# The ends of the two layers: projection bias by TensorE, update and last copy of p in halves, last normalisation ahead of the last expert's sum

## The chip, the cores and the metric

The kernel runs on the 8 cores of one Trainium2 chip, in one launch. Each core works alone on its own part of the data; no core waits for another. The time is device microseconds of the slowest core, as a median over runs. On every core five engines run side by side, each with a queue of its own in program order: TensorE (PE) for matrix products, VectorE (DVE), ScalarE (ACT), GpSimd (POOL), and SyncE (SP), which only issues transfers here. They wait for each other through semaphores. Results of matrix products land in PSUM, here eight banks of 128 x 512 fp32.

## The reference, cut to what matters

Two layers follow each other. Each takes the normalised input xn and does

```python
x = x + s * g            # s: attention + projection, g: silu of a mixture of experts
xn = _layernorm(x)
```

Layer 0 works on `(4, 512, 128)`: block-causal attention with 16 heads of width 8, then `out @ proj_w.T + proj_b`, and 8 experts of which 2 count for a token. Layer 1 works on the same 4 sequences of 512 tokens: full attention with 16 heads of width 64 and a relative bias, a projection without a bias, and a router that picks 3 of 15 experts, with a shared one beside them. The gate is `silu(y) = y * (1 + tanh(y/2)) / 2`, so the kernel forms `th = tanh(acc/2)`, then `(th + 1) * acc`, then `0.5 * s` times that, and adds it to x.

## The kernel before, in words

**Work of a core.** A core holds 512 tokens of one sequence in layer 0 (NT = 4 tiles of 128 tokens) and finishes 256 of them in layer 1 (NO = 2 tiles). Every layer is one block of the program: five instruction streams written out by hand, one for each engine. A block ends when all five streams have ended; then the next block begins.

**Layer 0.** `attention0` goes through 4 groups of 4 heads, `experts0` through 8 experts, two in each group, woven into one order. After the loops stand, on TensorE: `tensor_turned` (transposes of the last group's output), `tensor_down` of expert 7 (L700), `tensor_turn` (transposes of z0 into bank 0, L794), `tensor_out` (the projection into bank 1, L800) and `keep_busy` with BUSY[2] = 9 products of a zero tile whose results nobody reads (L124). On VectorE: the last normalisation, `vector_accumulate` of expert 7 (L714, one instruction a tile), the gate (L738), the sum of projection and bias into `s` (L990), `u_gated` (L744), and x (L747). On ScalarE: the copy of bank 0 into `zts` (L1073), and the tanh (L733).

**Layer 1.** `attention1` works on 16 steps t (pairs of heads times two halves of the keys). In each, ScalarE forms p32 = exp (L1282) and its fp16 part ph (L1288), another engine the rest pl = p32 - ph (L1295), and TensorE weights the values with both (`tensor_weighted`, L1319, L1321, L1323: 24 products of 128 x 65 or less, 12 for each of the two heads j). At the last step t = 15 the rest is formed by two engines: head 0 by GpSimd (L1295), head 1 by VectorE (`vector_low`, L1303). `experts1` works on experts in pairs; the last is pair 7: `tensor_down` (L1394), `vector_accumulate` (L1408, 4 instructions, a wait between the second and the third).

After the loops TensorE has: a part of the projection (L1516), `tensor_down(7)`, `tensor_weighted(15)`, `tensor_out(5, 7)` (L1516), `tensor_turn(7)` (the transposes of the last two heads, L1504), and `tensor_out(7, 8)` (L1516), the last product. VectorE has `vector_low`, `vector_accumulate(7)`, `vector_normalise(7)` (L1329, L1331), the gate (L738), `u_gated` (L744) and the sum into `own` (L747). ScalarE has the last copies of p, the two relus of pair 7 (L1386), the tanh (L733) and the copy of the last transposes into `zts` (L1736). SyncE then stores `own`.

What sets the order is the code as it is written: each engine carries out its stream as it stands, and semaphores alone couple them.

Of the kernel before, what the change touches and what calls it, by code (L numbers as in the profile page):

```python
# [13 lines left out]
P = 128  # L14
# [3 lines left out]
ALU = mybir.AluOpType  # L18
# [9 lines left out]
H = 16  # L28
# [14 lines left out]
BUSY = (14, 4, 9, 13, 2, 11)  # L43
# [539 lines left out]
def experts0(nc, m, xh, xl, w, gu_split, cw, acc, bank, route, maxima_taken,  # L583
# [121 lines left out]
    def vector_accumulate(dve, e):  # L705
# [19 lines left out]
def update(nc, m, tag, nt, x, s, acc, s_ready, acc_ready):  # L725
# [4 lines left out]

    def scalar(act):
        acc_ready(act)
        nc.scalar.activation(th[:], acc[:], ACT.Tanh, scale=0.5).then_inc(sem["th_ready"], 1)  # L733

    def vector_gate(dve):
        acc_ready(dve)
        dve.wait_ge(sem["th_ready"], 1)
        nc.vector.scalar_tensor_tensor(th[:], th[:], 1.0, acc[:], ALU.add, ALU.mult  # L738
                                       ).then_inc(sem["gate_ready"], 1)

    def vector(dve):
        dve.wait_ge(sem["gate_ready"], 1)
# [10 lines left out]
def layer0(nc, m, k, x, w, loaded, later, const_parts):  # L753
# [3 lines left out]
    with ExitStack() as ctx:  # L757
# [11 lines left out]
        s = m.sb("s0", [P, NT, C])  # L769
# [11 lines left out]
        upd = update(nc, m, "u0", NT, x[:], s[:], acc, lambda eng: eng.wait_ge(g["s_ready"], 1),  # L781
                     lambda eng: eng.wait_ge(moe["accumulated"], E0))
        zt, proj_out = bank[:, 0, :], bank[:, 1, :].rearrange("p (t c) -> p t c", c=C)
        block = ctx.enter_context(nc.Block())
# [127 lines left out]
        def _(dve):  # L912
# [51 lines left out]
            for quad in range(0, NG0 + 2):  # L964
# [171 lines left out]
def attention1(nc, m, k, xh, xl, w, han, z1, bank, v_done):  # L1136
# [147 lines left out]
    def scalar_high_p(act, t):  # L1284
# [3 lines left out]
        nc.scalar.activation(ph[:, t % 2], p32[:, t % 2], ACT.Copy).then_inc(s["hi_ready"], 1)  # L1288

    def gpsimd_low(pool, t):  # L1290
# [3 lines left out]
        some = slice(0, 1 if t == H - 1 else 2)  # L1294
        nc.gpsimd.tensor_tensor(pl[:, t % 2, some], p32[:, t % 2, some], ph[:, t % 2, some],  # L1295
                                ALU.subtract).then_inc(s["lo_ready"], 1)

    def vector_low(dve):

        t, some = H - 1, slice(1, 2)  # L1300
        dve.wait_ge(s["hi_ready"], t + 1)
# [795 lines left out]
```

## Time and profile before

| | us |
| --- | --- |
| median of 3 runs | 196.91 |
| the 3 runs | 194.98, 196.91, 197.77 |
| the profiled execution | 195.06 |
| its span, on the slowest core (core 1) | 193.3 |
| spans of the other cores | 191.5 to 193.1 |
| TensorE busy in the span | 180.5 (93%) |
| VectorE busy | 136.1 (70%) |
| ScalarE busy | 117.9 (61%) |
| GpSimd busy | 102.9 (53%) |

The span runs from the first to the last instruction of a core. The profiled execution took 1.8 us more than the longest span. Layer 0 ends at 101.1 us of core 1's span and layer 1's last addition starts at 190.57 us; what follows it is the store of the output. Busy shares are means over the whole span and say little of the two ends, so those are read instruction by instruction.

### The profile page before, as it was taken

What the parts mean: (1) busy time and instruction counts of PE and PEld (TensorE: products, weight loads), DVE (VectorE), ACT (ScalarE), POOL (GpSimd) and SP (SyncE); (2) the same over time, 40 slices, a digit from 0 to 9 for tenths busy, and PEclk for the clock granted to TensorE, in tenths of its full rate; (3) what the DMA queues carried; (4) which work ended last, traced back from release to release, by engine and by line L of the source; (5) the groups of instructions that cost most, each with busy time, mean ns of one, the idle gap of its engine ahead of it and who ended that gap; (6) DMA issues with size and microseconds to landing.
All of it is one profiled execution on the core that took longest, in us unless ns stands there. A gap on an engine that the chain in (4) does not pass through costs nothing. (4 is left out here: it accounts for less than half of the span.)

```text
span 193.3 us, 4539 instructions; the slowest of 8 cores (191.5 to 193.3 us)
## 1 busy us (share of the span) xinstructions
PE 180.5 (93%) x1766; PEld 107.6 (56%) x1766; DVE 136.1 (70%) x299; ACT 117.9 (61%) x201; POOL 102.9 (53%) x123
## 2 busy tenths in 40 slices
PE   7599999999999999999879789999999999999992
PEld 2145334437637456555645335677776677778881
DVE  0567898999999999674576589684847566471352
ACT  2245343977976977778220347868595959556640
POOL 8383220485986994999404010674554545485630
PEclk9999999999999999999999999999999999999998
DMA  6881699900212301001004910000000000000000
GB/s 138 213 317 26 92 219 212 238 3 20 80 46 71 78 20 41 20 24 41 5 0 110 381 52 3 0 5 0 3 0 3 0 5 0 3 0 3 0 3 27
DMA packets 11348, 12.11 MB, mean 63 GB/s; under 512 B 632, under 2 KB 9128, under 8 KB 11200
## 3 DMA queue, kind: packets, MB, share of 16 engines
q1 hardware_dynamic: 11184, 11.55, 22.3%
q10 hardware_dynamic: 144, 0.28, 0.5%
q8 instruction: 14, 0.23, 0.5%
q14 instruction: 6, 0.05, 0.1%
HBM read 11.66 MB, written 0.17 MB: 61 GB/s over the span
## 5 line engine op out<-in xcount | busy, mean ns | idle before, releaser
L1295 POOL TENSOR_TENSOR a_pl<-a_p,a_ph 128x1024 f16<-128x1024 f32 (+1 forms) x16 | 33.6, 2100 | 33.5 <-ACT a_ph L1288 33.5
L1282 ACT ACTIVATE a_p<-bank 128x1024 f32<-128x1024 f32 x16 | 16.3, 1022 | 15.3 <-PE bank L1273 13.2
L124 PE MATMUL bank<-idle 128*128 128x512 f16 x79 | 21.7, 399 | 4.1 <-DVE n_var L149 2.0
L673 POOL TENSOR_TENSOR e_hid<-e_th,e_up 128x512 f32<-128x512 f32 x15 | 20.1, 1337 | 8.0 <-issue 3.8
L531 ACT ACTIVATE a_pt<-bank 128x1024 f32<-128x1024 f32 (+2 forms) x24 | 21.2, 882 | 3.2 <-PE bank L518 3.2
L477 DVE TENSOR_REDUCE a_top<-bank 128x2 f16<-128x384 f32 (+2 forms) x24 | 19.1, 824 | 1.4 <-PE bank L450 0.9
L1230 DVE TENSOR_REDUCE a_mx<-bank 128x2 f16<-128x1024 f32 x16 | 19.6, 1222 | 0.3 <-PE bank L1219 0.3
L1288 ACT ACTIVATE a_ph<-a_p 128x1024 f16<-128x1024 f32 x16 | 16.9, 1057 | 0.3
L700 PE MATMUL bank<-w_down,e_hid 128*128 128x128 f32 x128 | 16.3, 281 | 0.0
L613 POOL TENSOR_TENSOR w_gul<-w_gu,w_guh 128x512 f16<-128x512 f32 x8 | 10.6, 1322 | 10.4 <-ACT w_guh L609 10.4
L124 PEld LDWEIGHTS bank<-idle 128*128 128x128 f16 x79 | 7.9, 103 | 14.0 <-issue 6.3
L700 PEld LDWEIGHTS bank<-w_down,e_hid 128*128 128x128 f32 x128 | 14.9, 191 | 1.1 <-issue 0.9
L1408 DVE SCALAR_TENSOR_TENSOR acc<-bank,cw,acc 128x128 f32<-128x128 f32 x32 | 9.8, 347 | 8.1 <-PE bank L1394 7.9
L665 DVE SCALAR_TENSOR_TENSOR e_th<-e_th,e_gate 128x512 f32<-128x512 f32 x16 | 13.1, 832 | 2.6 <-ACT e_th L655 2.6
L648 ACT ACTIVATE e_up<-bank,e_upb 128x512 f32<-128x512 f32 x16 | 11.0, 689 | 6.3 <-PE bank L117 6.3
L660 POOL TENSOR_SCALAR e_up<-e_up 128x512 f32<-128x512 f32 x16 | 10.1, 630 | 8.9 <-ACT e_up L648 7.9
L1246 DVE CAST a_negs<-bank 128x256 f16<-128x256 f32 x8 | 3.4, 425 | 15.8 <-PE bank L1238 15.8
L1321 PE MATMUL bank<-v_parts,a_ph 128*128 128x64 f16 x128 | 13.4, 195 | 0.0
L1319 PE MATMUL bank<-v_parts,a_pl 128*128 128x65 f16 x128 | 13.4, 193 | 0.0
L1323 PE MATMUL bank<-v_parts,a_ph 128*128 128x65 f16 x128 | 13.4, 192 | 0.0
L639 DVE TENSOR_SCALAR e_gate<-bank,more 128x512 f32<-128x512 f32 x16 | 11.9, 742 | 1.7 <-PE bank L117 1.6
L1319 PEld LDWEIGHTS bank<-v_parts,a_pl 128*128 128x128 f16 x128 | 11.9, 96 | 0.8 <-POOL a_pl L1295 0.2
(204 smaller groups left out, 480.9 us busy)
## 6 DMA issues: line engine op xcount, KB each, us to landing
han<-rb_scratch SPq DMA_DIRECT2D x3, 1024.0 KB, 13.3
w_gu<-in_gu SPq DMA_DIRECT2D x8, 256.0 KB, 7.7
w_e<-in_e SPq DMA_DIRECT2D x4, 512.0 KB, 8.1
w_late<-in_late SPq DMA_DIRECT2D x16, 96.0 KB, 2.0
w_down<-in_down SPq DMA_DIRECT2D x1, 1024.0 KB, 10.6
more<-in_more SPq DMA_DIRECT2D x1, 553.0 KB, 7.1
w_proj<-in_proj SPq DMA_DIRECT2D x1, 512.0 KB, 9.3
first<-in_first ACTq DMA_DIRECT2D x1, 269.5 KB, 5.6
```

Source lines behind the costliest of these rows:

```text
L124: nc.tensor.matmul(out, idle[:, 0:P], idle[:], start=True, stop=True)
L477: ins = nc.vector.reduce_max(top[:, g % 2, i, 64 * pair:64 * pair + 64:32], smax[:, :, at:at + SEEN[i]], AXX)
L531: nc.scalar.activation(pt[:, c % 3, 2 * pair:2 * pair + 2, 0:w], st[:, :, 0:w], ACT.Exp, scale=scale).then_inc(s["exp_done"], 1)
L673: nc.gpsimd.tensor_tensor(hid[:, u % 4, :], th[:, u % 3, :], up[:, u % 3, :], ALU.mult).then_inc(s["hid_done"], 1)
L700: ins = nc.tensor.matmul(out[:, i * C:(i + 1) * C], hid[:, (2 * e + half) % 4, i * P:(i + 1) * P], w["down"][:, e, half, :], start=half == ...
L1230: nc.vector.reduce_max(mx[:, p % 2, i, 0:P:D1], smax[:], AXX).then_inc(s["max_taken"], 1)
L1282: nc.scalar.activation(p32[:, t % 2], st[:], ACT.Exp).then_inc(s["exp_done"], 1)
L1288: nc.scalar.activation(ph[:, t % 2], p32[:, t % 2], ACT.Copy).then_inc(s["hi_ready"], 1)
L1295: nc.gpsimd.tensor_tensor(pl[:, t % 2, some], p32[:, t % 2, some], ph[:, t % 2, some], ALU.subtract).then_inc(s["lo_ready"], 1)
L1319: nc.tensor.matmul(ob, pl[:, t % 2, j, cols], v1[:, ch, 2 * p + j, 0:DV], start=(ch, j, i) == (0, 0, 0), stop=False)
L1321: nc.tensor.matmul(ob[:, 0:D1], ph[:, t % 2, j, cols], v1[:, ch, 2 * p + j, DV:], start=False, stop=False)
L1323: ins = nc.tensor.matmul(ob, ph[:, t % 2, j, cols], v1[:, ch, 2 * p + j, 0:DV], start=False, stop=(ch, j, i) == (NT - 1, 1, NO - 1))
```

## The change

In **layer 0** the projection's bias is no longer added by VectorE. `tensor_out` first issues four fp32 products of the identity with the bias tile into bank 1, ahead of its wait for `zts`, and the projection accumulates onto them. The sum into `s` and the tile itself are gone; `u_gated` reads bank 1. The last expert's sum signals once after two tiles and once after four, and the tanh and the gate run in two halves, each behind its own signal. The idle products after the projection are 6 instead of 9.

In **layer 1** the last step's fp16 copy of p is made in two halves, one for each head; VectorE forms both rests, and GpSimd none of step 15. TensorE weights head 0 as soon as its rest is there, and `tensor_weighted(15)` stands ahead of `tensor_down(7)`; `tensor_turn(7)` stands ahead of `tensor_out(5, 7)`. VectorE normalises ahead of the last expert sum, ScalarE copies the last transposes ahead of the tanh. The tanh and the gate are in halves here too, but both halves wait for the whole sum.

```diff
-BUSY = (14, 4, 9, 13, 2, 11)
+BUSY = (14, 4, 6, 13, 2, 11)
...
+            if e == E0 - 1 and t == NT // 2 - 1:
+                ins.then_inc(s["accumulated"], 1)
         ins.then_inc(s["accumulated"], 1)
...
+    parts = [slice(0, nt // 2), slice(nt // 2, nt)]
+
     def scalar(act):
-        acc_ready(act)
-        nc.scalar.activation(th[:], acc[:], ACT.Tanh, scale=0.5).then_inc(sem["th_ready"], 1)
+        for i, some in enumerate(parts):
+            acc_ready(act, i)
+            nc.scalar.activation(th[:, some], acc[:, some], ACT.Tanh, scale=0.5
+                                 ).then_inc(sem["th_ready"], 1)
 
     def vector_gate(dve):
-        acc_ready(dve)
-        dve.wait_ge(sem["th_ready"], 1)
-        nc.vector.scalar_tensor_tensor(th[:], th[:], 1.0, acc[:], ALU.add, ALU.mult
-                                       ).then_inc(sem["gate_ready"], 1)
+        for i, some in enumerate(parts):
+            acc_ready(dve, i)
+            dve.wait_ge(sem["th_ready"], i + 1)
+            nc.vector.scalar_tensor_tensor(th[:, some], th[:, some], 1.0, acc[:, some], ALU.add,
+                                           ALU.mult).then_inc(sem["gate_ready"], 1)
...
         def tensor_out(pe):
+            for t in range(NT):
+                nc.tensor.matmul(proj_out[:, t, :], k["id"], w["proj0_b"], start=t == 0,
+                                 stop=False)
             pe.wait_ge(g["zts_ready"], 1)
             for t in range(NT):
                 ins = nc.tensor.matmul(proj_out[:, t, :], zts[:, t * P:(t + 1) * P], w["proj0"],
-                                       start=True, stop=True)
+                                       start=False, stop=t == NT - 1)
...
-            dve.wait_ge(g["out_ready"], 1)
-            nc.vector.tensor_tensor(s[:], proj_out, w["proj0_b"].unsqueeze(1).to_broadcast(
-                [P, NT, C]), ALU.add).then_inc(g["s_ready"], 1)
             upd["vector"](dve)
...
-        nc.scalar.activation(ph[:, t % 2], p32[:, t % 2], ACT.Copy).then_inc(s["hi_ready"], 1)
+        if t < H - 1:
+            nc.scalar.activation(ph[:, t % 2], p32[:, t % 2], ACT.Copy).then_inc(s["hi_ready"], 1)
+        else:
+            for j in range(2):
+                nc.scalar.activation(ph[:, t % 2, j], p32[:, t % 2, j], ACT.Copy
+                                     ).then_inc(s["hi_ready"], 1)
...
-        t, some = H - 1, slice(1, 2)
-        dve.wait_ge(s["hi_ready"], t + 1)
+        t = H - 1
         dve.wait_ge(s["pv_done"], t - 1)
-        nc.vector.tensor_tensor(pl[:, t % 2, some], p32[:, t % 2, some], ph[:, t % 2, some],
-                                ALU.subtract).then_inc(s["lo_last"], 1)
+        for j in range(2):
+            dve.wait_ge(s["hi_ready"], t + 1 + j)
+            nc.vector.tensor_tensor(pl[:, t % 2, j], p32[:, t % 2, j], ph[:, t % 2, j],
+                                    ALU.subtract).then_inc(s["lo_last"], 1)
...
-        pe.wait_ge(s["lo_ready"], t + 1)
-        if t == H - 1:
-            pe.wait_ge(s["lo_last"], 1)
+        if t < H - 1:
+            pe.wait_ge(s["lo_ready"], t + 1)
...
         for j in range(2):
+            if t == H - 1:
+                pe.wait_ge(s["lo_last"], j + 1)
...
+            att["tensor_weighted"](pe, H - 1)
             moe["tensor_down"](pe, NK - 1)
-            att["tensor_weighted"](pe, H - 1)
+            tensor_turn(pe, NK - 1)
             tensor_out(pe, NK - 3, NK - 1)
-            tensor_turn(pe, NK - 1)
             tensor_out(pe, NK - 1, NK)
...
+            att["vector_normalise"](dve, NK - 1)
             moe["vector_accumulate"](dve, NK - 1, link)
-            att["vector_normalise"](dve, NK - 1)
             upd["vector_gate"](dve)
...
+            scalar_turned(act, NK - 1)
             upd["scalar"](act)
-            scalar_turned(act, NK - 1)
```

How the streams then stand is shown at three places. The first is VectorE at the end of layer 0, from the last expert's sum on; in brackets stand the semaphores that an instruction waits for (`th_ready`: the tanh; `out_ready`: the projection). Before:

```order
L714 SCALAR_TENSOR_TENSOR acc<-bank,cw,acc 128x128 [waits e0_accumulated,g0_cw_ready,e0_down_done]
L714 SCALAR_TENSOR_TENSOR acc<-bank,cw,acc 128x128 x3
L738 SCALAR_TENSOR_TENSOR u_th<-u_th,acc 128x512 [waits u0_th_ready,e0_accumulated]
L990 TENSOR_TENSOR s<-bank,more 128x512 [waits l0_out_ready]
L744 SCALAR_TENSOR_TENSOR u_gated<-s,u_th 128x512 [waits l0_s_ready,u0_gate_ready]
L747 TENSOR_TENSOR x<-x,u_gated 128x512 [waits u0_gated]
```

After the change (L745, L751 and L754 are L738, L744 and L747 of before):

```order
L714 SCALAR_TENSOR_TENSOR acc<-bank,cw,acc 128x128 [waits e0_accumulated,g0_cw_ready,e0_down_done]
L714 SCALAR_TENSOR_TENSOR acc<-bank,cw,acc 128x128 x3
L745 SCALAR_TENSOR_TENSOR u_th<-u_th,acc 128x256 [waits u0_th_ready,e0_accumulated] x2
L751 SCALAR_TENSOR_TENSOR u_gated<-bank,u_th 128x512 [waits l0_out_ready,u0_gate_ready]
L754 TENSOR_TENSOR x<-x,u_gated 128x512 [waits u0_gated]
```

The sum into `s` is gone, and `u_gated` itself waits for the projection.

The second place is TensorE at the end of layer 1, from the last expert's product on, before (the products of `tensor_weighted` repeat in threes):

```order
L1516 MATMUL bank<-w_proj,zts 128x128 x3
L1394 MATMUL bank<-w_e,e_hid 128x128 [waits e1_hid_done]
L1394 MATMUL bank<-w_e,e_hid 128x128 x3
L1319 MATMUL bank<-v_parts,a_pl 128x65 [waits a1_lo_last,a1_lo_ready]
L1321 MATMUL bank<-v_parts,a_ph 128x64
L1323 MATMUL bank<-v_parts,a_ph 128x65
...
L1516 MATMUL bank<-w_proj,zts 128x128 [waits l1_zts_ready]
L1516 MATMUL bank<-w_proj,zts 128x128 x3
L1504 MATMUL bank<-first,z 128x128 [waits a1_row_kept,l1_zts_ready,a1_q_done,a1_o_taken]
L1504 MATMUL bank<-first,z 128x128
L1516 MATMUL bank<-w_proj,zts 128x128 [waits l1_zts_ready]
```

After the change (L1331 to L1335 are L1319 to L1323, L1406 is L1394, L1528 is L1516 and L1516 is L1504):

```order
L1331 MATMUL bank<-v_parts,a_pl 128x65 [waits a1_lo_last]
...
L1331 MATMUL bank<-v_parts,a_pl 128x65 [waits a1_lo_last]
...
L1406 MATMUL bank<-w_e,e_hid 128x128 [waits e1_hid_done]
L1406 MATMUL bank<-w_e,e_hid 128x128 x3
L1516 MATMUL bank<-first,z 128x128 [waits a1_row_kept,l1_zts_ready,a1_q_done,a1_o_taken]
L1516 MATMUL bank<-first,z 128x128
L1528 MATMUL bank<-w_proj,zts 128x128 [waits l1_zts_ready]
L1528 MATMUL bank<-w_proj,zts 128x128 x3
```

The weighting comes first, in two parts with a wait each, then the expert's product, then the transposes, then both parts of the projection.

The third place is VectorE at the end of layer 1, before:

```order
L1303 TENSOR_TENSOR a_pl<-a_p,a_ph 128x512 [waits a1_pv_done,a1_hi_ready]
L1408 SCALAR_TENSOR_TENSOR acc<-bank,cw,acc 128x128 [waits e1_accumulated,e1_down_done]
L1408 SCALAR_TENSOR_TENSOR acc<-bank,cw,acc 128x128
L1408 SCALAR_TENSOR_TENSOR acc<-bank,cw,acc 128x128 [waits l1_chain]
L1329 RECIPROCAL a_r<-bank 128x4 [waits a1_pv_done]
L1331 TENSOR_TENSOR z<-bank,a_r 128x2x2x64 [waits a1_r_ready]
L738 SCALAR_TENSOR_TENSOR u_th<-u_th,acc 128x256 [waits u1_th_ready,e1_accumulated]
```

After the change (L1314 is L1303, L1341 and L1343 are L1329 and L1331, L1420 is L1408):

```order
L1314 TENSOR_TENSOR a_pl<-a_p,a_ph 128x512 [waits a1_hi_ready,a1_pv_done]
L1314 TENSOR_TENSOR a_pl<-a_p,a_ph 128x512 [waits a1_hi_ready]
L1341 RECIPROCAL a_r<-bank 128x4 [waits a1_pv_done]
L1343 TENSOR_TENSOR z<-bank,a_r 128x2x2x64 [waits a1_r_ready]
L1420 SCALAR_TENSOR_TENSOR acc<-bank,cw,acc 128x128 [waits e1_accumulated,e1_down_done]
L1420 SCALAR_TENSOR_TENSOR acc<-bank,cw,acc 128x128 [waits l1_chain]
L745 SCALAR_TENSOR_TENSOR u_th<-u_th,acc 128x128 [waits u1_th_ready,e1_accumulated] x2
```

A second rest has come in, and the two instructions of the normalisation stand ahead of the four of the sum.

## Rows read from the trace of the kernel before

**Rows 1.** Timeline, VectorE, end of layer 0 (start us, us, engine line op tiles, idle before).
```profile
96.06 1.12 DVE L714 SCALAR_TENSOR_TENSOR acc<-bank,cw,acc 128x128 f32<-128x128 f32 x4 [1.20 <-PE bank L700]
97.96 0.69 DVE L738 SCALAR_TENSOR_TENSOR u_th<-u_th,acc 128x512 f32<-128x512 f32 x1 [0.77 <-ACT u_th L733]
98.57 0.68 DVE L990 TENSOR_TENSOR s<-bank,more 128x512 f32<-128x512 f32 x1
99.36 0.69 DVE L744 SCALAR_TENSOR_TENSOR u_gated<-s,u_th 128x512 f32<-128x512 f32 x1
```

**Rows 2.** Timeline, TensorE, end of layer 0 and begin of layer 1.
```profile
94.08 1.95 PE L700 MATMUL bank<-w_down,e_hid 128*128 128x128 f32 x16
95.86 0.60 PE L794 MATMUL bank<-first,z 128*128 128x128 f32 x4
97.15 1.16 PE L800 MATMUL bank<-more,zts 128*128 128x128 f32 x8 [0.69 <-ACT zts L1073]
98.14 2.11 PE L124 MATMUL bank<-idle 128*128 128x512 f16 x9
101.11 2.96 PE L124 MATMUL bank<-idle 128*128 128x512 f16 x13 [0.86 <-PEq L757]
104.47 0.49 PE L181 MATMUL bank<-more,n_xn 128*128 128x128 f32 x2 [0.40 <-DVE n_xn L154]
```

**Rows 3.** Timeline, ScalarE, end of layer 0.
```profile
96.50 0.60 ACT L1073 ACTIVATE zts<-bank 128x512 f32<-128x512 f32 x1 [2.47 <-PE bank L794]
97.22 0.63 ACT L733 ACTIVATE u_th<-acc 128x512 f32<-128x512 f32 x1
```

**Rows 4.** Timeline, TensorE, end of layer 1.
```profile
183.84 1.13 PE L1516 MATMUL bank<-w_proj,zts 128*128 128x128 f32 x8
185.30 1.16 PE L1394 MATMUL bank<-w_e,e_hid 128*128 128x128 f32 x8 [0.32 <-ACT e_hid L1386]
186.31 0.20 PE L1319 MATMUL bank<-v_parts,a_pl 128*128 128x65 f16 x1
...
187.06 1.13 PE L1516 MATMUL bank<-w_proj,zts 128*128 128x128 f32 x8
188.35 0.44 PE L1504 MATMUL bank<-first,z 128*128 128x128 f32 x2 [0.15 <-DVE z L1331]
189.26 0.71 PE L1516 MATMUL bank<-w_proj,zts 128*128 128x128 f32 x4 [0.47 <-ACT zts L1736]
```

**Rows 5.** Timeline, VectorE, end of layer 1.
```profile
184.55 0.69 DVE L1303 TENSOR_TENSOR a_pl<-a_p,a_ph 128x512 f16<-128x512 f32 x1 [2.95 <-ACT a_ph L1288]
186.49 1.25 DVE L1408 SCALAR_TENSOR_TENSOR acc<-bank,cw,acc 128x128 f32<-128x128 f32 x4 [1.25 <-PE bank L1394]
187.66 0.17 DVE L1329 RECIPROCAL a_r<-bank 128x4 f32<-128x4 f32 x1
187.87 0.42 DVE L1331 TENSOR_TENSOR z<-bank,a_r 128x256 f32<-128x256 f32 x1
...
190.11 0.42 DVE L744 SCALAR_TENSOR_TENSOR u_gated<-bank,u_th 128x256 f32<-128x256 f32 x1 [1.38 <-PE bank L1516]
```

**Rows 6.** Timeline, ScalarE, end of layer 1.
```profile
183.46 1.06 ACT L1288 ACTIVATE a_ph<-a_p 128x1024 f16<-128x1024 f32 x1
184.40 0.84 ACT L1386 ACTIVATE e_hid<-bank,more 128x256 f32<-128x256 f32 x2
187.78 0.42 ACT L733 ACTIVATE u_th<-acc 128x256 f32<-128x256 f32 x1 [2.54 <-DVE acc L1408]
```

**Rows 7.** Timeline, GpSimd, end of layer 1.
```profile
184.59 1.66 POOL L1295 TENSOR_TENSOR a_pl<-a_p,a_ph 128x512 f16<-128x512 f32 x1 [1.56 <-ACT a_ph L1288]
```

**Rows 8.** Windows, core 1: us, busy time of each engine, granted clock, DMA share, GB/s.
```profile
98.00:104.00 6.00, 5.14 (x25) 2.12 (x24) 4.25 (x14) 0.00 (x0) 1.14 (x2) 1.00 0.08 10
```

**Rows 9.** The same view, core 2, early in layer 0, and its timeline of TensorE there.
```profile
16.00:17.00 1.00, 1.00 (x3) 0.15 (x1) 0.38 (x2) 0.54 (x1) 0.00 (x0) 0.50 0.00 0
...
16.21 1.06 PE L124 MATMUL bank<-idle 128*128 128x512 f16 x2
```

More of the change, by code:

```diff
@@ L729, in update @@
     sem = m.sems(tag, "th_ready gate_ready gated x_ready")
+    parts = [slice(0, nt // 2), slice(nt // 2, nt)]
     def scalar(act):
-        acc_ready(act)
-        nc.scalar.activation(th[:], acc[:], ACT.Tanh, scale=0.5).then_inc(sem["th_ready"], 1)
+        for i, some in enumerate(parts):
+            acc_ready(act, i)
+            nc.scalar.activation(th[:, some], acc[:, some], ACT.Tanh, scale=0.5
+                                 ).then_inc(sem["th_ready"], 1)
     def vector_gate(dve):
-        acc_ready(dve)
-        dve.wait_ge(sem["th_ready"], 1)
-        nc.vector.scalar_tensor_tensor(th[:], th[:], 1.0, acc[:], ALU.add, ALU.mult
-                                       ).then_inc(sem["gate_ready"], 1)
+        for i, some in enumerate(parts):
[3 more added lines that the diff above has]
+                                           ALU.mult).then_inc(sem["gate_ready"], 1)
     def vector(dve):
-        dve.wait_ge(sem["gate_ready"], 1)
+        dve.wait_ge(sem["gate_ready"], 2)
         s_ready(dve)
@@ L768, in layer0 @@
         zts = m.sb("zts0", [P, S])
-        s = m.sb("s0", [P, NT, C])
         g = m.sems("l0", "chain idle_ready row0_ready preset glob_ready zt_ready zts_ready out_ready s_ready")
@@ L780, in layer0 @@
                        lambda pe: pe.wait_ge(att["exp_done"], STEPS))
-        upd = update(nc, m, "u0", NT, x[:], s[:], acc, lambda eng: eng.wait_ge(g["s_ready"], 1),
-                     lambda eng: eng.wait_ge(moe["accumulated"], E0))
         zt, proj_out = bank[:, 0, :], bank[:, 1, :].rearrange("p (t c) -> p t c", c=C)
+        upd = update(nc, m, "u0", NT, x[:], proj_out, acc, lambda eng: eng.wait_ge(g["out_ready"], 1),
+                     lambda eng, i: eng.wait_ge(moe["accumulated"], E0 - 1 + (i + 1)))
         block = ctx.enter_context(nc.Block())
@@ L1293, in gpsimd_low @@
             pool.wait_ge(s["pv_done"], t - 1)
-        some = slice(0, 1 if t == H - 1 else 2)
-        nc.gpsimd.tensor_tensor(pl[:, t % 2, some], p32[:, t % 2, some], ph[:, t % 2, some],
+        nc.gpsimd.tensor_tensor(pl[:, t % 2], p32[:, t % 2], ph[:, t % 2],
                                 ALU.subtract).then_inc(s["lo_ready"], 1)
     def vector_low(dve):
-        t, some = H - 1, slice(1, 2)
-        dve.wait_ge(s["hi_ready"], t + 1)
+        t = H - 1
         dve.wait_ge(s["pv_done"], t - 1)
-        nc.vector.tensor_tensor(pl[:, t % 2, some], p32[:, t % 2, some], ph[:, t % 2, some],
-                                ALU.subtract).then_inc(s["lo_last"], 1)
+        for j in range(2):
+            dve.wait_ge(s["hi_ready"], t + 1 + j)
+            nc.vector.tensor_tensor(pl[:, t % 2, j], p32[:, t % 2, j], ph[:, t % 2, j],
+                                    ALU.subtract).then_inc(s["lo_last"], 1)
     def tensor_weighted(pe, t):
         p, u = divmod(t, 2)
-        pe.wait_ge(s["lo_ready"], t + 1)
-        if t == H - 1:
-            pe.wait_ge(s["lo_last"], 1)
+        if t < H - 1:
+            pe.wait_ge(s["lo_ready"], t + 1)
         v_done(pe, t)
@@ L1464, in layer1 @@
                      lambda eng: eng.wait_ge(g["out_ready"], NO),
-                     lambda eng: eng.wait_ge(moe["accumulated"], NK))
+                     lambda eng, i: eng.wait_ge(moe["accumulated"], NK))
         def values(u):
@@ L1816, in low @@
             def low(p, u):
-                if 0 <= p < NK:
+                if 0 <= p < NK and 2 * p + u < H - 1:
                     att["gpsimd_low"](pool, 2 * p + u)
```

## The prediction

> **What bounds the kernel now.** I read the page's busy shares first (TensorE 93%), then, since the edit touches two short stretches only, the timeline of each engine there, and the chain of waits through layer 1's end. TensorE's 93% says nothing here: both ends are chains in which the engines hand over to one another.
>
> At the end of **layer 0** VectorE carries the chain. Its sum of the last expert ends at 97.18, ScalarE's tanh runs 97.22 to 97.85, then VectorE does gate, bias sum, `u_gated` and x without a pause, starting at 97.96, 98.57 and 99.36, with x 0.73 behind that [rows 1, 3]. TensorE's projection ends at 98.31 [rows 2], before the bias sum starts at 98.57: it isn't waited for.
>
> At the end of **layer 1** the weighting of step 15 starts at 186.31 [rows 4]. Two things release it at once: GpSimd's half of the rest, done at 184.59 + 1.66 = 186.25 [rows 7], and TensorE itself, which came through `tensor_down` only then. The weighted products issue until 187.06, but VectorE sits in the four sums until about 187.7 and normalises then, 187.87 to 188.29 [rows 5]; transposes at 188.35, copy, last product at 189.26, `u_gated` at 190.11 [rows 4, 5]. The tanh (187.78 to 188.20) [rows 6] and the gate are done long before. So before, the path is sum, normalisation, transposes, copy, projection.
>
> **Steps of size used below.** In an unbroken run an fp32 product of 128x128 takes two records of 0.111 us (16 records from 94.08 to 95.86), the transposes one; behind an idle stretch eight records take 0.99 (97.15 to 98.14), 0.10 more [rows 2]. A result is there about 0.17 after the last issue (94.08 + 1.95 = 96.03 against 95.86). From the last product's end (189.26 + 0.71 = 189.97) VectorE needs 0.14 to start [rows 4, 5], of which I take 0.12 for a modelled end. Elsewhere a hand-over takes 0.03 to 0.05. ScalarE's next instruction starts 0.12 before the end of the one ahead (183.46 + 1.06 against 184.40) [rows 6], VectorE's 0.08 (97.96 + 0.69 against 98.57) [rows 1]. By size: tanh 0.63 for 512 columns and 0.42 for 256, so 0.31 for 128 [rows 3, 6]; VectorE 0.69 and 0.42, so 0.29 [rows 1, 5].
>
> **Layer 0, part by part.** TensorE: the transposes start at 95.86 as before and issue until 96.30. The four bias products are 8 records, 0.89, to 97.19. They fill the 0.69 us idle ahead of the projection [rows 2], which so far starts at 97.15 behind ScalarE's copy (96.50 to 97.10) [rows 3]. So it starts 0.04 late, but without the idle start's 0.10: issue ends at 98.08, the result is there at 98.25, and `u_gated` may start at 98.37. Other end for the bias: if none of it hides (a start behind 97.15, 0.89 later), `u_gated` comes at 99.26. I take the hidden value, since the bias products wait for nothing that isn't there at 96.30.
> The gate: half a sum is ready at 96.06 + 0.56 + 0.03 = 96.65, but ScalarE is in its copy until 97.10. First tanh half 96.98 to 97.40, second 97.28 to 97.70 (the whole sum is ready at 97.18). VectorE's halves: 97.43 to 97.85, 97.77 to 98.19; `u_gated` could start at 98.23. The projection's 98.37 is later and decides. Removing the bias sum thus exposes a wait for TensorE of some 0.15. Gain: 99.36 - 98.37 = **0.99 us**, bounds 0.10 (above) and 1.13 (gate alone).
> The 6 idle products end at 98.08 + 6 x 0.215 + 0.17 = 99.54, x at 98.37 + 0.73 + 0.69 = 99.79, so they don't hold up the layer's end; 9 of them would, by 0.4. TensorE's gap to layer 1 is about 0.6, before 0.86 [rows 2]. ScalarE, GpSimd and SyncE have nothing left there. The loads of layer 1 are issued when it starts, and move along.
>
> **Layer 1.** ScalarE's copy of p, 1.06, becomes two of about 0.63 (the tanh's time for that shape), 183.46 to 184.09 and 183.97 to 184.60; the relus shift by 0.08, and `hid` is ready at 185.32 instead of 185.24 [rows 6]. VectorE's rests of 0.69: 184.12 to 184.81, 184.73 to 185.42. TensorE is free at 183.84 + 0.89 = 184.73 [rows 4]. Head 0 is weighted at 184.85, 12 products in half of 0.75 (186.31 to 187.06), to 185.22; head 1 at 185.46, to 185.83. GpSimd's 1.66 us is gone from the path: this start is 0.85 earlier than 186.31. The bound for the VectorE rest is the row of 0.69 and the 1.66 of the same shape on GpSimd beside it; GpSimd is idle now, so 0.69.
> `tensor_down(7)` is the price: its operands are ready at 185.32, but it now stands behind a wait for `lo_last` and starts at 185.83, not 185.30. Queued behind it are the last sum, tanh and gate. Its 8 records issue until 186.72, the sum starts at 185.83 + 0.89 + 0.17 + 0.02 = 186.91 instead of 186.49 and ends at 188.16.
> Before that VectorE normalises: reciprocal at 186.02, z 186.23 to 186.65 [rows 5]. Transposes at 186.72 (behind `tensor_down`), copy until about 187.6, under `tensor_out(5, 7)` (186.94 to 187.83), last product issued until 188.27, `u_gated` possible at 188.56.
> Now the **other chain is last**: sum 188.16, tanh halves 188.19 to 188.50 and 188.38 to 188.69, gate halves 188.53 and 188.72 to 189.01, `u_gated` at **189.05** against 190.11: gain **1.06 us**. Halving buys nothing here, since both halves wait for the whole sum: unsplit, 0.42 + 0.42 and two hand-overs give 189.06. Bounds: 0.45, if the halves don't overlap (0.35 later, from 0.31 and 0.29 each, twice, against their overlap) and `tensor_down` starts after an idle stretch and one hand-over more (0.25); and 1.55, if the copies cost the chain nothing and the projection's 188.56 decides.
> Here a rule speaks against the edit. The Trainium skill, "VectorE: DVE Perf Modes", section on the TRN2 errata, says that each instruction of VectorE and ScalarE with a source in SBUF pays a fixed latency, so that small tiles pay it once each, and advises tiles of 512 or more; the halves have 128. By its figures (224 cycles plus columns at 1.2 GHz, 151 plus columns at 0.96) a half costs 0.29 and 0.29, an estimate that agrees with the sizes above, and paid in full each time the layer's gain would be near 0.7. The rows show the next instruction starting before the last one's end, so I stay at 1.06.
>
> **Sum.** 0.99 + 1.06 = 2.05, say 2.0 us, 1.0%. The profiled execution took 195.06 (span 193.3 and 1.8 around it): it would take 193.1. The runs shown are 194.98, 196.91 and 197.77, with 195.06 a fourth; their median, 196.91, would give 194.9. The spread, mostly not in the two ends, is wider than the gain. I take the mean of the four, 196.2, less 2.0: **194.2 us**.
>
> **Rivals.**
> *The bias doesn't hide.* Bank 1's products issue late, or the projection behind them. For it: TensorE has only 0.85 between 96.30 and 97.15 for 0.89 of work. Against: it waits for nothing. Gain of layer 0 down to 0.1 to 0.4: 195.0.
> *The delayed expert product eats the gain of layer 1.* The stall for head 1's rest grows if VectorE's rests or ScalarE's copies take longer than their rows. Gain 0.45 to 0.6: 194.7.
> *Nothing comes of it that can be measured*, as the runs' spread of 2.8 us covers it: 195.5 to 196.9.
> *Slower: TensorE's clock falls at the layers' border.* The 3 idle products fewer leave less activity there. Core 2 early in layer 0 shows the price: clock 0.50, which is 1.2 GHz, and two idle products in 1.06, some 0.43 each against 0.215 [rows 2, 9]. At the low level layer 1's 13 idle products would take 5.6 instead of 2.96, end near 105.7, and hold up the transposes, due at 104.47 - 0.99 = 103.48, by 2.2 us; those are 8 products, 16 records of 0.11 at the high level, so 1.8 more. With 4.0 lost and 2.0 gained: 198.2. It decides from some 2 us lost, which is the idle products alone at the low level. Against it: the clock is 1.00 from 98 to 104 with a gap of 0.86 [rows 8, 2], and the gap gets shorter. The Trainium skill, "TensorE: Matmul & The Clock Gate", Part 1, has an idle TensorE fall to half rate; by that rule a shorter gap speaks against this rival too.
>
> **How the numbers follow.** Forecast 0.66, bias exposed 0.10, expert product 0.12, nothing measurable 0.09, clock 0.03. Range: forecast 194.2 with the bounds of its two terms (1.55 + 1.13 = 2.7 to 1.3 gained) and the base between the runs of 195.0 and 197.8, where a median of a few runs rarely sits at an end: **192.7 to 196.2**; that takes in the second and third rivals. Two per cent (3.9 us) is about what a measurement of this kernel can tell from no change. Faster by more asks twice the gain, or a lucky pair of medians: 0.06. Slower by more needs the clock: 0.02. Within: 0.92.
>
> **What would show it.** In layer 0: `u_gated` starts right behind the projection, 2.2 to 2.4 us after the start of the last expert's sum (before 3.3), with 8 records of bias between transposes and projection and no idle of 0.69 there. In layer 1: `u_gated` starts 5.6 us after the last copy of p starts (before 6.65), released by the gate and not the projection; VectorE idle between z and the sum for about 0.25; a stall of TensorE of about 0.25 between the two heads; no GpSimd at step 15. Granted clock 1.00 across the border. Wrong if `u_gated` of layer 1 still waits for the last product, if the halves take over 0.35 apiece end to end, or if layer 1 from its start to step 15 is longer by more than 0.2.

## The result and the profile after

| | before | changed |
| --- | --- | --- |
| median, us | 196.09 (20 runs) | 193.94 (20 runs) |
| lowest, us | 194.42 | 192.66 |
| ratio, 95% interval | | 0.9895 (0.9869 to 0.9921) |
| profiled execution, us | 195.06 | 195.16 |
| longest and shortest span of a core, us | 193.3, 191.5 | 193.3, 189.6 |

The changed kernel is 1.05% faster, with its interval 0.8% to 1.3%, or 1.6 to 2.6 us, which is a change below the bound of 2%. The forecast was 194.2 us and 2.0 us of gain. One run of the 20 of each kernel took over 20 us more than the others (218.9 and 216.65; in the changed kernel's, four cores were at a mean clock of 0.84 to 0.85), and doesn't count in the ratio.

The two profiled executions took the same time, and this must be read first. Core 4 of the changed kernel has a span of 193.3 us at a mean clock of 0.982, while the seven others have 189.6 to 190.8. So the changed kernel's ends are read on core 1, which was at full clock. The columns are as before: start, duration, engine, line, operation, tiles, idle time ahead of it.

Layer 0's end, VectorE, with layer 1's first instruction (L745, L751 answer to L738, L744 of [rows 1]):

```profile
94.11 1.13 DVE L714 SCALAR_TENSOR_TENSOR acc<-bank,cw,acc 128x128 f32<-128x128 f32 x4 [1.21 <-PE bank L700]
95.56 0.76 DVE L745 SCALAR_TENSOR_TENSOR u_th<-u_th,acc 128x256 f32<-128x256 f32 x2 [0.32 <-ACT u_th L738]
96.47 0.69 DVE L751 SCALAR_TENSOR_TENSOR u_gated<-bank,u_th 128x512 f32<-128x512 f32 x1
97.19 0.69 DVE L754 TENSOR_TENSOR x<-x,u_gated 128x512 f32<-128x512 f32 x1
98.21 0.87 DVE L144 BATCH_NORM_STATS2 n_stats<-x 128x6 f32<-128x128 f32 x4 [0.33 <-PEq L764]
```

TensorE beside it:

```profile
93.91 0.60 PE L800 MATMUL bank<-first,z 128*128 128x128 f32 x4
94.35 1.06 PE L805 MATMUL bank<-more,first 128*128 128x128 f32 x8
95.24 1.12 PE L809 MATMUL bank<-more,zts 128*128 128x128 f32 x8
96.19 1.46 PE L124 MATMUL bank<-idle 128*128 128x512 f16 x6
98.21 2.97 PE L124 MATMUL bank<-idle 128*128 128x512 f16 x13 [0.56 <-PEq L764]
```

The eight bias records (L805) fill the gap of 0.69 us in [rows 2]; no idle time stands ahead of the projection any more. `u_gated` starts 2.36 us after the last sum starts (before 3.30), 0.11 behind the projection's end at 96.36. The second half of the gate ends at 96.32, almost at the same time; which of the two releases `u_gated` is settled by an experiment below.

Layer 1's end, VectorE, and under it ScalarE ([rows 5, 6]):

```profile
181.29 1.29 DVE L1314 TENSOR_TENSOR a_pl<-a_p,a_ph 128x512 f16<-128x512 f32 x2 [2.59 <-ACT a_ph L1298]
183.22 0.18 DVE L1341 RECIPROCAL a_r<-bank 128x4 f32<-128x4 f32 x1 [0.64 <-PE bank L1335]
183.44 0.42 DVE L1343 TENSOR_TENSOR z<-bank,a_r 128x256 f32<-128x256 f32 x1
184.20 1.25 DVE L1420 SCALAR_TENSOR_TENSOR acc<-bank,cw,acc 128x128 f32<-128x128 f32 x4 [0.33 <-PE bank L1406]
185.90 0.49 DVE L745 SCALAR_TENSOR_TENSOR u_th<-u_th,acc 128x128 f32<-128x128 f32 x2 [0.45 <-ACT u_th L738]
186.49 0.42 DVE L751 SCALAR_TENSOR_TENSOR u_gated<-bank,u_th 128x256 f32<-128x256 f32 x1
186.95 0.42 DVE L754 TENSOR_TENSOR own<-own,u_gated 128x256 f32<-128x256 f32 x1
```

```profile
180.56 1.15 ACT L1298 ACTIVATE a_ph<-a_p 128x512 f16<-128x512 f32 x2
181.60 0.84 ACT L1398 ACTIVATE e_hid<-bank,more 128x256 f32<-128x256 f32 x2
184.41 0.38 ACT L1748 ACTIVATE zts<-bank 128x256 f32<-128x256 f32 x1 [1.97 <-PE bank L1516]
185.48 0.51 ACT L738 ACTIVATE u_th<-acc 128x128 f32<-128x128 f32 x2 [0.69 <-DVE acc L1420]
```

And TensorE ([rows 4]), from the first product of head 0's weighting; the first product of head 1's is at 182.65:

```profile
182.04 0.20 PE L1331 MATMUL bank<-v_parts,a_pl 128*128 128x65 f16 x1
...
182.65 0.20 PE L1331 MATMUL bank<-v_parts,a_pl 128*128 128x65 f16 x1
...
183.02 1.13 PE L1406 MATMUL bank<-w_e,e_hid 128*128 128x128 f32 x8
184.00 0.38 PE L1516 MATMUL bank<-first,z 128*128 128x128 f32 x2
184.21 1.50 PE L1528 MATMUL bank<-w_proj,zts 128*128 128x128 f32 x12
```

The order of the two chains has turned round. The projection is done at 184.21 + 1.50 = 185.71, and `u_gated` starts at 186.49 only, behind sum, tanh and gate. From the start of the last copy of p to it are 5.93 us (before 6.65).

**A core's time, cut in five.** The marks that recur below are: VectorE's first instruction (4.2 to 6.2 us into the span, when its input lands); *front*, from there to the last expert's sum; **A**, from that sum to layer 1's first VectorE instruction; *middle*, to the last copy of p; **B**, to the end of the addition into `own`. The store follows. On each of the 8 cores of both kernels the middle is 82.35 or 82.36, A is 5.04 or 5.05 before and 4.10 changed, B 7.54 or 7.55 before and 6.81 or 6.82 changed. So the two ends give 0.95 + 0.73 = **1.68 us**, to a hundredth. Front is 89.9 on nearly all, but 91.31 on one core before and 92.86 on core 4 changed. That is where the profiled executions' difference went: core 1 of before was the slowest because its input landed late (first instruction at 6.15); core 4 of the changed kernel started 1.25 earlier and had ends shorter by 1.68, but lost 2.95 in its front. (The expectations below write B of before as 7.53, and the middle as 77.26; the traces give 7.54 and 82.35.)

These marks see the span alone. What a run takes beyond its longest span is 1.80 us in the mean of 23 runs of before and 1.87 in 20 of the changed kernel, so 0.07 of the 1.68 is given back there; no run shows why.

### The profile page after: what moved, and what is told of

Read it like the earlier page. It is cut to its first block and busy times, and to the rows that moved or that the text cites. A ratio compares the mean times of both kernels' runs of the same rounds, so it can differ in the third digit from the quotient of the medians.

```text
span 193.3 us, 4553 instructions; the slowest of 8 cores (189.6 to 193.3 us)
## 1 busy us (share of the span) xinstructions
PE 183.7 (95%) x1771; PEld 108.6 (56%) x1771; DVE 136.5 (71%) x301; ACT 118.1 (61%) x204; POOL 101.2 (52%) x122
## 5 line engine op out<-in xcount | busy, mean ns | idle before, releaser
L1305 POOL TENSOR_TENSOR a_pl<-a_p,a_ph 128x1024 f16<-128x1024 f32 x15 | 31.9, 2128 | 32.0 <-ACT a_ph L1295 32.0
L124 PE MATMUL bank<-idle 128*128 128x512 f16 x76 | 23.1, 430 | 1.9 <-POOL idle L1084 1.3
L1295 ACT ACTIVATE a_ph<-a_p 128x1024 f16<-128x1024 f32 x15 | 15.9, 1057 | 0.3
L1420 DVE SCALAR_TENSOR_TENSOR acc<-bank,cw,acc 128x128 f32<-128x128 f32 x32 | 9.8, 347 | 7.2 <-PE bank L1406 6.9
L1331 PE MATMUL bank<-v_parts,a_pl 128*128 128x65 f16 x128 | 13.5, 193 | 0.1
L1335 PE MATMUL bank<-v_parts,a_ph 128*128 128x65 f16 x128 | 13.5, 192 | 0.0
L372 ACT ACTIVATE p_signed<-bank,first 128x512 f16<-128x512 f32 x8 | 5.5, 687 | 11.6 <-PE bank L117 11.6
## 6 DMA issues: line engine op xcount, KB each, us to landing
han<-rb_scratch SPq DMA_DIRECT2D x3, 1024.0 KB, 14.1
```

Source lines behind the costliest of these rows:

```text
L124: nc.tensor.matmul(out, idle[:, 0:P], idle[:], start=True, stop=True)
L1305: nc.gpsimd.tensor_tensor(pl[:, t % 2], p32[:, t % 2], ph[:, t % 2], ALU.subtract).then_inc(s["lo_ready"], 1)
L1331: nc.tensor.matmul(ob, pl[:, t % 2, j, cols], v1[:, ch, 2 * p + j, 0:DV], start=(ch, j, i) == (0, 0, 0), stop=False)
L1335: ins = nc.tensor.matmul(ob, ph[:, t % 2, j, cols], v1[:, ch, 2 * p + j, 0:DV], start=False, stop=(ch, j, i) == (NT - 1, 1, NO - 1))
```

## The experiments

All were read by A and B, which repeat within 0.02 between cores in all kernels but one, as single times don't.

**Either end alone.** The kernels have only the edits of one layer; the other layer is the code of before.

```diff
-        upd = update(nc, m, "u1", ...)         # layer 0's edits alone
+        upd = update_whole(nc, m, "u1", ...)   # update as before, and all of layer 1
```

> Only the edits of layer 0's end (bias by TensorE, sum signalled in two, tanh and gate in halves, 6 idle products); layer 1 as before. Two stretches are read: A, from the start of the last expert's sum in layer 0 to VectorE's first instruction of layer 1 (before 5.04, changed 4.10), and B, from the start of the last copy of p to the end of the addition into own (before 7.53, changed 6.81). Theory (the gain lies in the two end paths alone and adds up): A 4.10, B 7.53, time 0.94 us or 0.5% below before. Rival (part of the 2.1 us by which the runs differ comes from elsewhere, or one end gives back what the other gains): A 4.10 but the stretch between A and B differs from 77.26 by over 0.2, or the time falls by less than 0.3 or more than 1.6 us.

> Only the edits of layer 1's end; layer 0 as before. Theory: A 5.04, B 6.81, time 0.72 us or 0.4% below before. Rival: as for the kernel with layer 0's edits alone, B below 6.6 or above 7.0, or the time down by more than 1.4 us.

Measured: layer 0's edits alone A 4.09, middle 82.36, B 7.55, ratio 0.9965 (0.9921 to 1.0008). Layer 1's alone A 5.05, middle 82.36, B 6.81, ratio 0.9879 (0.9798 to 0.9959), from 4 runs. The ends are independent and add up, with nothing elsewhere in the span. The ratios can't show it: their intervals are 0.9 and 1.6 points wide, for effects of 0.5% and 0.4%. By its ratio layer 1's end alone gains 1.2%, three times what the marks allow; how often a core's clock fell, see the last section, differed between these few runs.

**Bias not hidden.** The four bias products behind the wait for `zts`.

```diff
-            for t in range(NT): ... k["id"], w["proj0_b"] ...
             pe.wait_ge(g["zts_ready"], 1)
+            for t in range(NT): ... k["id"], w["proj0_b"] ...
```

> The changed kernel with the four bias products behind TensorE's wait for zts, directly ahead of the projection: nothing hides them. Theory (they are hidden in the changed kernel, and the projection sets u_gated): A grows by 8 records of 0.111 and the 0.10 of a start behind idleness, less 0.05 by which they now delay the projection, so 4.10 to 5.0. Rival (the gate sets u_gated, the projection has slack): A grows by less than 0.6.

TensorE on core 1, and `u_gated` there:

```profile
96.84 1.16 PE L806 MATMUL bank<-more,first 128*128 128x128 f32 x8 [0.69 <-ACT zts L1079]
97.83 1.06 PE L809 MATMUL bank<-more,zts 128*128 128x128 f32 x8
...
99.00 0.69 DVE L751 SCALAR_TENSOR_TENSOR u_gated<-bank,u_th 128x512 f32<-128x512 f32 x1 [1.04 <-PE bank L809]
```

A 4.99. The idle 0.69 is back and all of the bias is on the path, +0.89: nearly the whole gain of layer 0 hangs on the place of four instructions. Counted from the start of the last sum, the projection ends 0.88 later than in the changed kernel (3.13 against 2.25) and `u_gated` starts 0.89 later. So it had no slack: in the changed kernel the projection releases it.

**Idle products at the border, 9 and 0 instead of 6.**

```diff
-BUSY = (14, 4, 6, 13, 2, 11)
+BUSY = (14, 4, 9, 13, 2, 11)    # the other kernel: (14, 4, 0, 13, 2, 11)
```

> The changed kernel with 9 idle products at the end of layer 0, as before the change. Theory (with the shorter path the 9 would end last and hold up the layer's end): they end 3 x 0.215 later than the 6, which is 0.4 behind x; A 4.50. Rival (the layer's end is set by VectorE with more than 0.6 of slack for TensorE): A 4.10.

> The changed kernel without any idle product at the end of layer 0 (6 to 0), so that TensorE is idle for some 1.8 us at the border instead of 0.56. Theory (the idle products there don't matter for the clock over such a gap): A 4.10, granted clock 1.00 in the 10 us from layer 1's start, the stretch from A to B 77.26 as before. Rival (the clock falls): a granted clock near 0.5 in a stretch behind layer 1's start, and the stretch from A to B longer by 1 to 4 us.

With 9: A 4.48. `u_gated` is unmoved at 2.35, but VectorE waits 0.72 instead of 0.33 at the border; the products became the end of the layer. With 0: A 4.10, middle 82.35 on all eight cores, and the clock stays, on core 4:

```profile
98.60 2.96 PE L124 MATMUL bank<-idle 128*128 128x512 f16 x13 [1.85 <-PEq L764]
...
97.00:99.00 2.00, 0.40 (x2) 0.23 (x3) 1.64 (x4) 0.00 (x0) 0.11 (x1) 1.00 0.00 0
99.00:101.00 2.00, 2.00 (x11) 0.90 (x10) 1.02 (x8) 0.00 (x0) 0.76 (x1) 1.00 0.74 201
```

1.85 us of idleness in a stretch where TensorE was else busy with full products didn't lower it here. The six cost nothing either.

**Tanh and gate whole again.**

```diff
-    parts = [slice(0, nt // 2), slice(nt // 2, nt)]
+    parts = [slice(0, nt)]
...
```

> The changed kernel with tanh and gate whole again in both layers, all else as changed. Theory: in layer 0 the halves buy 0.2, since the whole tanh can start only when the sum is complete: A 4.30, u_gated then released by the gate. In layer 1 they buy nothing, as both wait for the whole sum: B 6.75, 0.06 less than changed. Rival (a fixed cost per instruction, not overlapped, outweighs the halves): A stays at 4.10 and B falls to 6.6 or less.

VectorE at the end of layer 0 and of layer 1, core 1:

```profile
96.13 0.69 DVE L745 SCALAR_TENSOR_TENSOR u_th<-u_th,acc 128x512 f32<-128x512 f32 x1 [0.77 <-ACT u_th L738]
96.86 0.69 DVE L751 SCALAR_TENSOR_TENSOR u_gated<-bank,u_th 128x512 f32<-128x512 f32 x1
...
186.42 0.42 DVE L745 SCALAR_TENSOR_TENSOR u_th<-u_th,acc 128x256 f32<-128x256 f32 x1 [0.56 <-ACT u_th L738]
```

A 4.37: the halves are worth 0.27 in layer 0, more than expected. B 6.86: in layer 1 they are worth 0.05, where a cost of 0.06 was expected. The rival falls: the halves cost no more than they give back. Two tanh halves of 128 columns took 0.51 together and two gates 0.49; whole ones of 256 columns 0.42 and 0.42.

**Head 0's rest on GpSimd again**, with all orders as changed.

```diff
+        some = slice(0, 1 if t == H - 1 else 2)      # gpsimd_low
-        for j in range(2):                           # vector_low
+        for j in range(1, 2):
...
```

> The changed kernel, but head 0's rest of step 15 is formed by GpSimd and head 1's by VectorE, as before the change; copies of p in halves and all orders stay as changed. Theory (the two engines get in each other's way at their SBUF operands, as the 1.66 us of GpSimd's instruction against half of 2.13 suggests): the one that starts second waits for the first; GpSimd's takes 1.0 from the end of the first copy, VectorE's then ends 1.0 to 1.2 behind its start, and head 1's weighting starts 0.3 later than in the changed kernel: B 7.1 to 7.2. Rival (no hindrance, 1.66 is GpSimd's own time for that shape): GpSimd 1.66, VectorE 0.69, head 0's weighting at 2.4 from the copy's start, 0.8 later than changed, B about 7.2, but by GpSimd.

B 7.20. GpSimd and VectorE on core 7:

```profile
183.60 1.16 POOL L1306 TENSOR_TENSOR a_pl<-a_p,a_ph 128x512 f16<-128x512 f32 x1 [1.13 <-ACT a_ph L1298]
...
184.15 1.16 DVE L1315 TENSOR_TENSOR a_pl<-a_p,a_ph 128x512 f16<-128x512 f32 x1 [3.12 <-ACT a_ph L1298]
```

Here GpSimd starts first and takes 1.16, VectorE starts second and takes 1.16 instead of 0.69. Before, VectorE was first by 0.04 us, took 0.69, and GpSimd 1.66 [rows 5, 7]. Whoever comes second is held up by some 0.5. The Trainium skill, "SBUF — State Buffer", section "Who interferes with whom", says that a VectorE instruction with two inputs in SBUF contends with a GpSimd instruction that reads SBUF, and that whoever issues first has the port pair that both share for the whole instruction. The two traces agree: VectorE's ends 0.55 behind GpSimd's here (184.15 + 1.16 against 183.60 + 1.16), and GpSimd's 1.01 behind VectorE's before, in each case a little less than the instruction takes when it is first (0.69, 1.16). So giving both halves to VectorE, 1.29 for the two, buys 0.39 of B.

**Orders taken back one by one** in layer 1: the sum ahead of the normalisation on VectorE; the expert's product ahead of the weighting on TensorE.

```diff
-            att["vector_normalise"](dve, NK - 1)
             moe["vector_accumulate"](dve, NK - 1, link)
+            att["vector_normalise"](dve, NK - 1)
```

```diff
-            att["tensor_weighted"](pe, H - 1)
             moe["tensor_down"](pe, NK - 1)
+            att["tensor_weighted"](pe, H - 1)
```

> The changed kernel with the last expert's sum ahead of the last normalisation on VectorE again, all else as changed. Theory (the normalisation's place is what takes the copy and the projection off the path): the sum starts where it does now, z comes 2.1 later, and behind it transposes, then both parts of the projection, which now all stand behind the transposes: u_gated 1.3 to 1.5 later, B 8.2, slower than before the change (7.53). Rival (the gain of layer 1 came from the earlier weighting alone): B 6.8 to 7.1.

> The changed kernel with the last expert's product ahead of step 15's weighting on TensorE again, all else as changed. Theory: the product starts 0.55 earlier, but the weighting ends 1.2 later, and VectorE's normalisation and the sum queued behind it wait for that: sum 0.8 later, B 7.6, no better than before. Rival (the delayed expert product is what limits the changed kernel, so that putting it first helps): B 6.3 to 6.8.

Product first: B 7.59, as expected; it starts at once when `hid` is there, but the weighting, and with it normalisation and sum, comes 0.8 later. That one order taken back costs all that layer 1's end had gained (before 7.54). Sum first: B 8.29 or 8.30 on four cores, worse than before the change, and 8.60 to 9.61 on the four others. In both, as in the changed kernel, both last parts of the projection stand behind the transposes, so neither is the order of before; what they show is that the orders belong together. The spread over the last four cores was not expected. Core 4, TensorE, and windows there (sixth column: granted clock):

```profile
186.05 0.54 PE L1516 MATMUL bank<-first,z 128*128 128x128 f32 x2 [1.89 <-DVE z L1343]
186.38 2.76 PE L1528 MATMUL bank<-w_proj,zts 128*128 128x128 f32 x12
...
185.00:186.00 1.00, 0.00 (x0) 0.00 (x0) 0.96 (x4) 0.00 (x0) 0.00 (x0) 1.00 0.00 0
186.00:187.00 1.00, 0.95 (x5) 0.95 (x6) 0.00 (x0) 0.38 (x2) 0.00 (x0) 0.62 0.00 0
187.00:188.00 1.00, 1.00 (x7) 1.00 (x6) 0.49 (x2) 0.40 (x3) 0.00 (x0) 0.50 0.00 0
```

TensorE was idle for 1.89 us; on this core the clock then fell to 1.2 GHz and the 12 records took 2.76 instead of 1.50. On core 0, with the same 1.89 of idleness, the clock stayed at 1.00 and they took 1.50:

```profile
187.23 1.50 PE L1528 MATMUL bank<-w_proj,zts 128*128 128x128 f32 x12
```

**More of the same.** Transposes, copy and projection of layer 0 in halves, the bias earlier still; in layer 1 the sum signals tile 0 after its third instruction, and the update is in halves.

```diff
+            for t in range(NT): ... k["id"], w["proj0_b"] ...     # ahead of:
             att["tensor_turned"](pe, NG0 - 1)
...
+                if b == 1 and t == 0 and q == NE1 // 2 - 1:
+                    ins.then_inc(s["accumulated"], 1)
```

> The changed kernel with more of the same. Layer 0: the four bias products stand ahead of the last transposes of the attention output, in TensorE's 0.75 us of idleness there; transposes, copy into zts and projection run in two halves through banks 0 and 2. Layer 1: the last expert's sum signals tile 0 after its third instruction, so that the first tanh half starts before the sum ends; u_gated and the addition are in halves too. Theory (the end of layer 0 is set by the projection and behind it by the gate, the end of layer 1 by sum, tanh, gate): A 3.8 (u_gated released by the gate 0.3 earlier), B 6.45, in all 0.65 us below the changed kernel and 2.3 us or 1.2% below before. Rival (each further half pays its own start-up, some 0.2 us, and more than the overlap gives back): A 4.1 or more, B 6.8 or more, no gain over the changed kernel.

A 3.89, B 6.43, but front 90.03 instead of 89.92 on the cores whose front nothing else lengthened; ratio 0.9899 (0.9855 to 0.9944). Eight records are more than fit the idle time ahead of the transposes. So two of the products went back behind the transposes of z0:

```diff
-            for t in range(NT): ... k["id"], w["proj0_b"] ...
+            out_bias(0, NT // 2)
             att["tensor_turned"](pe, NG0 - 1)
...
             tensor_turn(pe)
+            out_bias(NT // 2, NT)
             tensor_out(pe)
```

> The version with further halves, with its bias products set apart: two ahead of the attention's last transposes, two behind the transposes of z0, so that neither group is longer than the idle time it stands in. There the front of the kernel, from VectorE's first instruction to the last expert's sum, was 0.11 longer (90.03 against 89.92), since eight records take 0.99 where 0.75 is idle. Theory (that 0.11 is the surplus of the four products): front 89.92, A 3.89, B 6.43, in all 2.25 us less than before the change and 0.6 less than changed. Rival (the halves of the copy cost the front something else, or two products behind the transposes delay the projection): front stays at 90.03, or A is 4.0.

Front 89.92, A 3.88, B 6.43: 2.27 us below before, 0.6 below changed. Median 193.35 of 6 runs (192.52 to 194.18), ratio 0.9886 (0.9827 to 0.9945). By the marks it beats both kernels; by the ratio, only the kernel of before. Of this, too, a part is given back outside the spans: a run takes 2.08 beyond its longest span here, against 1.80 before and 1.87 changed. So the whole time should gain about 2.0 on before and 0.4 on the changed kernel; why the rest outside grows is not shown. VectorE in layer 1, core 3 of the first of the two (the second has the same B), shows where the 0.38 comes from, the gate starting behind the sum without a wait for a whole tanh:

```profile
185.79 1.25 DVE L1439 SCALAR_TENSOR_TENSOR acc<-bank,cw,acc 128x128 f32<-128x128 f32 x4 [0.33 <-PE bank L1425]
187.24 0.55 DVE L745 SCALAR_TENSOR_TENSOR u_th<-u_th,acc 128x128 f32<-128x128 f32 x2 [0.20 <-ACT u_th L738]
187.71 0.48 DVE L752 SCALAR_TENSOR_TENSOR u_gated<-bank,u_th 128x128 f32<-128x128 f32 x2
```

**The scatter.** Three idle products of 128x512 added early in layer 0, among products of 1 and 8 columns.

```diff
             proj["tensor_last"](pe)
+            keep_busy(nc, k["idle"], bank[:, 2, :], 2)
             route["tensor_logits"](pe)
+            keep_busy(nc, k["idle"], bank[:, 2, :], 1)
```

> The same, with three more idle products of 128x512 early in layer 0: two behind the products of one column and one behind the router's of 8 columns (some 1.6 us of TensorE with hardly a column in the cores seen). In the runs so far the granted clock fell to 1.2 GHz right behind that stretch in some cores, which cost them 1.4 or 2.9 us, and such a core was the slowest in 8 of 19 runs of the changed kernel. Theory (the clock falls for that stretch of small products): no core with a mean clock below 0.993 in nearly all runs, front 90.4 to 90.6 on every core, the spread of the runs smaller, median about the same, 193 to 194. Rival (the fall has nothing to do with it): as many cores below 0.993 as before, median 0.5 above the version without them.

Front is 90.57 to 90.59 on six cores (90.69 and 91.14 on the two others, at full clock), so the three cost their full 0.66. But of 48 cores in its 6 runs none had a mean clock below 0.993, against 5 of 48 without them; the runs lie between 192.81 and 193.44. Median 193.22, ratio 0.9883 (0.9826 to 0.9939). Spread down from 1.7 to 0.6 us at the same median. Six runs each make this likely, not certain; the changed kernel's 14 cores of 152 and the 15 of 88 of the first of the two versions above speak for it too. The three products also move all that follows by 0.66, and no run separates the two.

## Why the prediction was right, and where not

**The whole.** 193.94 measured, 194.2 forecast, inside 192.7 to 196.2. The two end paths gave 1.68 us (1.61 with what is given back outside the span), where the sum said 2.05. The medians' 2.15 agrees better with 2.05, but the interval, 1.6 to 2.6, holds 1.68 too. In 22 other runs of before, taken with the experiments, a core with a mean clock below 0.993 was the slowest in 15, in the changed kernel's 19 in 8; the runs without such a core have means of 194.94 and 193.20, which are 1.74 apart. So the medians' surplus is in all likelihood the clock's, and that it brought the time to within 0.3 of the forecast was luck. The time was met more closely than its reasons.

The range is not built as it says, either: the lower bounds of its two terms, 0.10 and 0.45, add up to 0.55 of gain and not to 1.3. The measured 1.68 lies above both.

**Layer 0, 0.99 forecast, 0.95 measured.** The steps held: bias hidden (taking that away cost 0.89, the bound that had been worked out), the projection and not the gate releasing `u_gated` (2.36 after the sum's start, forecast 2.31), 6 idle products out of the way, 9 in the way by 0.4 (0.39 measured). Both bounds of the bias were well placed. Each half of the update was in its place, and worth 0.27 instead of the some 0.2 expected later.

**Layer 1, 1.06 forecast, 0.73 measured: the term that was mis-sized.** The mechanism was as said: two weightings with a stall between them (start of head 1 at 182.65), no GpSimd, the expert's product and the sum later, the gate last and the projection done before. From the copy's start, forecast and measured: rests begin 0.66, 0.73; head 1's weighting 2.00, 2.09; expert's product 2.37, 2.46; sum 3.45, 3.64; `u_gated` 5.59, 5.93. Two steps failed. The product's eight records took 183.02 to 184.00, 0.98, not 0.89: I read [rows 4]'s longer time as the price of an idle start and carried 0.111 over from layer 0, though the row of the very instruction was there. And four hand-overs took 0.07 to 0.11 where 0.03 to 0.05 was written: from the first copy half to its rest 0.10 (the half took 0.63, as forecast, 180.56 to 181.19; the rest starts at 181.29), from the second rest to head 1's weighting 0.07 (182.58 to 182.65), from the first tanh half, 0.31 long, to the gate 0.11 (185.79 to 185.90), from the gate to `u_gated` 0.09 (186.39 to 186.49). Of the 0.34 in all, the product makes 0.10 and the four hand-overs, each less what was written for it, 0.23. In the kernel before, the same copy handed over to the rest in 0.03 [rows 5, 6]; what makes the difference is not shown.

**The halves of layer 1.** "Halving buys nothing here" was off by 0.05, in favour of the halves. By the figures of the Trainium skill, "VectorE: DVE Perf Modes", the section on the TRN2 errata, paid in full each time, the layer would gain near 0.7, and it did gain 0.73; but not for that reason, as the kernel with whole gates shows. The fixed part of an instruction is real (0.31 for a tanh of 128 columns against 0.42 for 256); most of it was hidden, as the next one started before its end (two halves 0.51).

**The rivals.** The bias not hiding, and the clock falling at the border, didn't happen; with 0 idle products the second still didn't. The delayed expert product came at its price: VectorE's rests took 0.69 and 0.68, the stall for head 1 was 0.22 (0.25 forecast), and putting the product first is worse; but layer 1's gain, 0.73, lies between the forecast's 1.06 and this rival's 0.45 to 0.6. That nothing can be measured is out, as the interval ends at 0.9921. In the slower case the clock was looked for in the wrong place: it does fall, but early in layer 0 (as [rows 9] had shown) and, in one experiment, at the very end.

## What to carry to other kernels

Put the work that was taken off a busy engine into a gap that the trace shows on the idle one, ahead of its wait and not behind it: the same four instructions were worth 0.89 us or nothing. When a chain of many hand-overs is added up, take each duration from the row of that very instruction, count a hand-over with the upper end of what its rows show (here 0.03 to 0.11 us), and look for the chain that becomes last. Where whole times scatter by more than the effect, cut a core's time at marks that repeat to a hundredth and compare those.

## What the runs showed of the hardware that was not expected

Most of the scatter between runs of the changed kernel was TensorE's clock in one stretch. Core 4 of the changed kernel, windows (sixth column: granted clock) and TensorE:

```profile
14.00:15.00 1.00, 1.00 (x23) 0.77 (x21) 0.56 (x2) 0.99 (x4) 0.92 (x2) 1.00 0.31 103
15.00:16.00 1.00, 1.00 (x10) 0.52 (x8) 1.00 (x3) 0.60 (x1) 0.17 (x1) 0.89 0.10 22
16.00:17.00 1.00, 1.00 (x4) 0.30 (x3) 0.89 (x4) 0.05 (x1) 0.00 (x0) 0.50 0.21 37
...
13.88 0.17 PE L114 MATMUL bank<-g_rwh,xh 128*128 128x8 f16 x1
...
16.71 1.06 PE L124 MATMUL bank<-idle 128*128 128x512 f16 x2
```

TensorE counts as busy all the time, but from 12.48 to 14.1 with products of 1 and 8 columns, except three of 128. The clock stayed at 1.00 for over 1.5 us behind them, under products of 128 to 512 columns, then went to 1.2 GHz, and this core's front was 92.86 instead of 89.92. On the seven other cores the same stretch left it at 1.00. In 19 runs of the changed kernel 14 of 152 cores had a mean clock below 0.993, and in 8 runs such a core was the slowest and set the time: these took 194.28 to 195.97, the 11 others 192.66 to 194.00. In all kept traces together the front was over 91.2 on eleven cores, and on each of them the clock fell in this place, between 15 and 17 us into the span. That the narrow products are the reason is likely by the last experiment, not proved. But a busy share of 1.00 did not keep the clock up here.

The kernel alone doesn't decide whether a core's clock falls: with the same program and the same 1.89 us of idleness, one core's last 12 records took 1.50, another's 2.76. What decides between them stays open here.
